# One pair of edge tiles fewer in the tensor product and relational layers of a four-layer graph network

**Profile.** The page is one execution under the profiler, slowest core; times in us unless marked ns, Lnnn a source line. Parts: engine busy times, 40 slices in busy tenths (PEclk is TensorE's granted clock), DMA queues, the critical chain, the costliest instruction groups (busy, mean ns, idle before and its releaser), DMA issues. The chain is left out here.

```text
span 1574.1 us, 19539 instructions
## 1 busy us (share of the span) xinstructions
PE 1444.5 (92%) x5495; PEld 782.3 (50%) x5495; DVE 1014.1 (64%) x1968; ACT 615.4 (39%) x1531; POOL 846.3 (54%) x1009
## 2 busy tenths in 40 slices
PE   5987778979999999997998998999999979999995
PEld 3873224756666666675444444444444334434441
DVE  8868965549888888886744022689634248994341
ACT  2458994447777777772100111553000036310000
POOL 3777751147777777751043000347577725557774
PEclk9999999999999999998999999999999999999999
DMA  7000040044444444461900000149977724776776
GB/s 267 22 26 30 28 36 18 21 114 123 128 123 124 124 122 122 124 194 41 341 1 1 1 0 1 54 175 342 335 210 209 203 55 160 256 278 197 210 209 184
DMA packets 139354, 204.92 MB, mean 130 GB/s; under 512 B 72608, under 2 KB 74144, under 8 KB 139296
## 3 DMA queue, kind: packets, MB, share of 16 engines
q0 software_dynamic: 40832, 124.59, 27.0%
q1 hardware_dynamic: 98144, 79.54, 16.2%
q10 hardware_dynamic: 320, 0.07, 0.0%
HBM read 147.31 MB, written 56.83 MB: 130 GB/s over the span
## 5 line engine op out<-in xcount | busy, mean ns | idle before, releaser
L1587 DVE SCALAR_TENSOR_TENSOR counts_by_dst<-ps,comp,counts_by_dst 128x512 f32<-128x512 f32 x336 | 222.3, 743 | 32.4 <-ACT counts_by_src L1632 30.8
L1672 PE MATMUL ps<-basis,h_cols 128*128 128x512 f32 x512 | 223.6, 599 | 1.5 <-PEq L1267 1.5
L1166 ACT ACTIVATE hot_y<-hot,slot 128x128 f32<-128x128 f32 x608 | 184.9, 388 | 0.1
L1063 POOL DMA_INDIRECT h_cols<-up_table,nodes x152 | 147.9, 973 | 44.0 <-issue 22.8
L1228 PEld LDWEIGHTS ps<-hot_y,msg 128*128 128x128 f32 x1216 | 158.8, 196 | 21.2 <-issue 1.0
L764 POOL TENSOR_TENSOR rstd<-rstd,minus_half 128x1 f32<-128x1 f32 x32 | 17.4, 542 | 271.5 <-DVE rstd L755 271.5
L1228 PE MATMUL ps<-hot_y,msg 128*128 128x128 f32 x1216 | 161.4, 276 | 0.0
L1672 PEld LDWEIGHTS ps<-basis,h_cols 128*128 128x128 f32 x512 | 98.4, 193 | 124.8 <-issue 121.5
L1114 DVE TENSOR_TENSOR counts_by_dst<-counts_by_dst,ps 128x1024 f32 x77 | 94.0, 1221 | 46.6 <-PE ps L1230 46.4
L1230 PE MATMUL ps<-hot_y,msg 128*128 128x384 f32 x304 | 123.5, 488 | 0.0
L1542 POOL DMA_INDIRECT counts_by_src<-rel_table,list_rows x96 | 91.2, 950 | 52.7 <-issue 25.9
(11 more groups left out here) (302 smaller groups left out, 2561.8 us busy)
## 6 DMA issues: line engine op xcount, KB each, us to landing
rel_table<-counts_by_dst SPq DMA_DIRECT2D x16, 1024.0 KB, 6.2
rel_table<-counts_by_dst SPq DMA_DIRECT2D x8, 1280.0 KB, 6.5
rel_table<-counts_by_src SPq DMA_DIRECT2D x4, 2048.0 KB
basis<-in_L_gnn_basis SPq DMA_DIRECT2D x8, 1024.0 KB, 11.1
rel_table<-counts_by_dst SPq DMA_DIRECT2D x8, 768.0 KB, 3.5
edge_slots<-zeros SPq DMA_DIRECT2D x10, 512.0 KB, 4.7
hidden<-edge_slots SPq DMA_DIRECT2D x76, 64.0 KB, 2.4
weights<-in_L_gnn_W SPq DMA_DIRECT2D x4, 1024.0 KB, 14.0
```

What stands on the lines that cost most here:

```text
L1063: pool.indirect_dma_start(out=G[:, r, q, :], out_offset=None, in_=v.up_table, in_offset=bass.IndirectOffsetOnAxis(ap=nodes[r][:, q:q + 1], ...
L1166: last = act.activation(hot_y[b][:, q, m, :], hot[r][:, q, :], ACT.Copy, scale=slot[r][:, q, 4 + m:5 + m])
L1587: dve.scalar_tensor_tensor(row, ps[:, 4 * (t % 2) + b, :], comp[:, layer, k:k + 1], row, ALU.mult, ALU.add).then_inc(dve_mix, 1)
L1672: last = pe.matmul(ps[:, 4 * (t % 2) + b, :], hT[:, k, t * P:(t + 1) * P], basis[:, b, k, :], start=(k == 0), stop=(k == KT - 1))
```

**Timings so far.**

| what | value |
|---|---|
| median of 3 runs | 1573.73 us (1573.67 to 1574.66) |
| the profiled execution's time, its span | 1575.8 us, 1574.1 us |
| PE busy | 1444.5 us (92%) |
| DVE busy | 1014.1 us (64%) |
| POOL busy | 846.3 us (54%) |
| ACT busy | 615.4 us (39%) |
| mean granted TensorE clock | 0.979 |

**Reference program.**

```python
# layer 1, tensor product: per edge a small MLP gives 4 x 128 path weights
tpw = h @ W_mlp4 / jnp.sqrt(jnp.float32(W_mlp4.shape[0]))
w1, w2, w3, w4 = jnp.split(tpw, 4, axis=-1)
s0 = x0[sender]
s1 = x1[sender]
p1 = w1 * s0 * y0
p2 = (w2 * s0)[:, :, None] * y1[:, None, :]
p3 = w3[:, :, None] * s1 * y0[:, None, :]
p4 = w4 * jnp.einsum('eum,em->eu', s1, y1) / SQRT3
msg0 = jax.ops.segment_sum(m0, receiver, num_segments=num_nodes)
msg1 = jax.ops.segment_sum(m1, receiver, num_segments=num_nodes)
...
# layer 3, relational, run twice (relu after the first)
hb = jnp.einsum('nd,bdo->bno', h, basis)
coef = comp[etypes]
m = coef[:, 0, None] * hb[0][src]
for b in range(1, basis.shape[0]):
    m = m + coef[:, b, None] * hb[b][src]
m = m * norm[:, None]
agg = jax.ops.segment_sum(m, dst, num_segments=n)
out = agg + bias + h @ loop_w
```

**Patch.** Of each bin's pairs at most 255 slots are left over, so all bins together take at most (E + 8 x 255) / 256 pairs, rounded down: 75. The tensor product and the relational layers go over 75 pairs; the front stage, the arrays and the list of pairs keep 76. The tensor product's four-pair loop turns 18 times as before, and three pairs instead of four are written out behind it. Its loads of slots still fill all four buffers in the last turn, and the queue waits for the one that no pair uses before it loads the next layer's weights.

```diff
@@ class Shapes
+        self.USED = (self.E + self.BINS * (2 * P - 1)) // (2 * P)
+        assert self.USED <= self.PAIRS
@@ tensor_product_block
-    z, BINS, KT, N, D, PAIRS, ROW, HID = v.z, v.BINS, v.KT, v.N, v.D, v.PAIRS, v.ROW, v.HID
+    z, BINS, KT, N, D, PAIRS, ROW, HID = v.z, v.BINS, v.KT, v.N, v.D, v.z.USED, v.ROW, v.HID
...
-        STEPS = PAIRS // RING
-        LAST = STEPS - 1
+        LAST = (PAIRS - 1) // RING
+        TAIL = PAIRS - RING * LAST
+        assert RING * (LAST + 1) <= v.PAIRS
...
-            for r in range(RING):
-                pair(LAST, r, r + AHEAD < RING)
+            for r in range(TAIL):
+                pair(LAST, r, r + AHEAD < TAIL)
...
+            for r in range(TAIL, RING):
+                sp.wait_ge(slot_in[r], 32 * (LAST + 1))
             for n, name in enumerate(("L2_gnn_W1_0", "L2_gnn_W1_1", "L2_gnn_W2_0", "L2_gnn_W2_1")):
...
-            for r in range(RING):
+            for r in range(TAIL):
                 pair(LAST, r, at[r])
             last_bin = dve.value_load(v.tile_bin[0:1, PAIRS:PAIRS + 1], min_val=0, max_val=BINS - 1)
-            add_sums(PAIRS, last_bin, 1)
+            add_sums(PAIRS, last_bin, 1 - PAIRS % 2)
...
-            for r in range(RING):
-                pair(LAST, r, r + AHEAD < RING, r + 1 < RING)
+            for r in range(TAIL):
+                pair(LAST, r, r + AHEAD < TAIL, r + 1 < TAIL)
@@ relational_layer
-    z, BINS, KT, N, D, TILES, PAIRS = v.z, v.BINS, v.KT, v.N, v.D, v.TILES, v.PAIRS
+    z, BINS, KT, N, D, PAIRS = v.z, v.BINS, v.KT, v.N, v.D, v.z.USED
+    TILES = 2 * PAIRS
...
-    assert TILES == HOT_STEPS * HOTS + HOTS // 2 and PAIRS % BANKS_SET == 0 and EARLY % 4 == 0
+    assert 0 < TILES - HOT_STEPS * HOTS and EARLY % 4 == 0
...
-        one_hots(HOT_STEPS, HOTS // 2)
+        one_hots(HOT_STEPS, TILES - HOT_STEPS * HOTS)
```

**Outcome.** Faster: a run takes 0.7% less time than it did.

The changed kernel took 1564.4 us (median of 4 runs, 1563.16 to 1565.13) where the kernel before took 1574.2 us (median of 4 runs beside it): 9.8 us less, ratio 0.993 with a 95% interval of 0.9918 to 0.9942, which is 9.1 to 12.9 us less. The two profiled executions have spans of 1561.5 and 1574.1 us, 12.6 us apart; 1.9 us of that arose ahead of the loop that the change touches, where the two kernels are the same.

The account below looks back on a forecast made before the run. TensorE was taken to bound the product loop, and the last arrivals of gathered rows the relational layers' ends. 4.84 + 2.83 + 2.80 = 10.5 us off 1573.7 gives 1563.2 us; predicted 1563.3, range 1561.3 to 1565.8.

Parts of the forecast that it names:

- The loop is bound by TensorE, so a pair is worth one spacing of 4.84 us: Tensor product loop: TensorE, busy 358.24 of 361.50 us, sets the pace; one pair fewer saves 4.84 us.
- The pair that goes is a full one, and the two cheaper ones at the end stay: Pairs written out behind the product loop: two cheaper ones remain, so the dropped one is full, 4.84 us.
- The added wait for the unused slot and the earlier need of the weights cost nothing: Queue ahead of four 1 MB weight loads: delay of a few us, needed only after mixing and norm; saves no time.
- Each relational layer ends one arrival earlier, 2.83 and 2.80 us: End of both relational layers: the last arrival of gathered rows goes, saving TensorE's last group gap, 2.83 and 2.80 us.
- GpSimd's issue sets the pace at the end: End of the relational layers: by GpSimd's back-to-back gather issue alone, each gap would be 2.5 us.
- A fall of TensorE's clock as the strongest way to a slower end: Shifted phases drop TensorE from 2.4 to 1.2 GHz; 30 us of dense work takes 60, giving 1593 us; slower: 0.02.

**Why the prediction was right, with the relational term too small.**

The kernel went from 1574.2 to 1564.4 us. The main cause of these 9.8 us (9.1 to 12.9 by the ratio's interval): one pair that holds no edge fell out of three streams at places where nothing else could fill the time. It took 4.84 us of TensorE in the tensor product loop, and in each relational layer some 2.5 us of GpSimd's gather issue plus 0.5 to 0.7 us of late landing. With one pair fewer in the tensor product alone the kernel took 1572.7 us, with one fewer in the relational layers alone 1569.76 us, against 1576.63 us of the kernel before on the same chip. The prediction was 10.4 us less, 1563.3 us with a range of 1561.3 to 1565.8 (its own sum gives 1563.2).

- **The loop is bound by TensorE, so a pair is worth one spacing of 4.84 us.** Right. Behind the tenth add the spacing is 4.845 us with 75 pairs and with 76. With one pair fewer in the product alone the loop was 4.9 us shorter; with 72 pairs instead of 75 in the product it was 15.5 us shorter, three spacings and 1.0 us of a faster start. Between the profiles of the kernel before and of the changed kernel the loop differs by only 3.9 us. The changed kernel's first ten pairs took 0.9 us more, at a granted clock of 0.66 from 338 to 348 us where the kernel before had 0.83. Loops of 75 and of 76 pairs show both starts in other runs, so this belongs to no part of the change.
- **The pair that goes is a full one, and the two cheaper ones at the end stay.** Right. VectorE's last add of sums comes 8.3 us after the third last in both kernels.
- **The added wait for the unused slot and the earlier need of the weights cost nothing.** Right. From the loop's last sum to the next layer's first projection it took 61.0 us before and 60.6 us after, and 60.0 us with 72 pairs.
- **Each relational layer ends one arrival earlier, 2.83 and 2.80 us.** The mechanism was right, the term was mis-sized: 5.6 us were forecast for both layers, and the traces show 2.8 and 3.5 us between the two profiles, 6.3 us, and 3.5 and 3.5 us, 7.0 us, between two kernels that ran on one chip with 76 and 75 pairs in these layers. The step that failed was to read the price from the last gap between two groups. Those gaps of the kernel before scatter, 3.34, 3.39 and 2.80 us in layer 1; the first two lie between these groups and the one at 1560.31 us:

```profile
1553.58 1.98 PE L1696 MATMUL ps<-h_rows,hot 128*128 128x512 f32 x4 [1.11 <-DMA h_rows<-rel_table,list_rows]
...
1556.92 1.98 PE L1696 MATMUL ps<-h_rows,hot 128*128 128x512 f32 x4 [1.36 <-DMA h_rows<-rel_table,list_rows]
```

GpSimd issues a pair in 2.5 us, but where all 256 rows are row 0 the pairs land about 3.2 us apart, so the delay grows from one padding pair to the next. In layer 1 of the changed kernel the second gather of each of its three padding pairs starts at 1539.32, 1541.83 and 1544.33 us, and TensorE's groups on them at 1544.06, 1547.31 and 1550.46 us: 4.7, 5.5 and 6.1 us later. The chain of waits shows the last landing, first of the kernel before, then of the changed one (start us, us, what):

```profile
1556.27 6.71 DMA h_rows<-rel_table,list_rows
1562.98 0.13 issue
1563.11 1.99 PE ps L1696 x4
```

```profile
1544.33 6.01 DMA h_rows<-rel_table,list_rows
1550.34 0.13 issue
1550.46 1.99 PE ps L1702 x4
```

The last landing takes 6.71 us for the fourth of four padding pairs and 6.01 us for the third of three. So the pair is worth 2.5 + 0.7 = 3.2 us here, and the remaining 0.3 us of layer 1's 3.5 lie ahead of the last gather. In layer 0 the last gather starts 2.4 us earlier in its layer and its group follows after 6.12 us instead of 6.59. One such difference lies within the scatter of the landings: with 75 pairs that group came 6.1 to 8.1 us after the last gather in different runs. What carries the reading is that with different rows for the padding pairs the growth is gone: the last landing took 3.69 us (of 75 pairs) and 3.62 us (of 76, on another chip), and a pair was then worth 2.4 and 2.6 us, the issue and nothing more.

- **GpSimd's issue sets the pace at the end.** Only a lower bound in the prediction, and right as such. The Trainium skill, Perfetto Trace Analysis, section What "DMA-bound" means, names the case in which the issuing engine's track is solid DMA slices and the window shows descriptor generation, not the movement of data. By that rule, the traces agree where the rows differ (0.95 us for a gather and 0.30 us between two, 2.5 us for a pair in two layers), and do not where all rows are one: there the landings are slower than the issue.
- **A fall of TensorE's clock as the strongest way to a slower end.** A long one did not come: the mean granted clock was 0.979 before and 0.98 after. A short one did, near the end of layer 0 of the changed kernel, at 0.50 from 1250.3 to 1253.5 us:

```profile
1249.21 2.86 PE L1702 MATMUL ps<-weights,w_up 128*128 128x512 f32 x4 [1.89 <-DMA weights<-rel_table,list_rows]
1251.86 4.69 PE L1702 MATMUL ps<-h_rows,hot 128*128 128x512 f32 x8
```

Three groups took 2.86 us, and 4.69 us for two, instead of 1.98 each. It cost nothing, as the last group still waited 1.00 us for its rows.

The terms as the traces show them, 4.84 + 6.3 = 11.1 us, exceed the forecast sum of 10.5 us by less than the interval of the measurement can tell; the ratio gives 11.0 us, the medians 9.8 us. That the medians lie nearer to the forecast than the traces do is scatter and no merit of the sum.

**What to carry to other kernels.**

Padding that is put last in a stream is paid in full at the end of that stage, at the rate of whichever engine is the limit there, so what a dropped item is worth is read per stage: the steady spacing where the engine is saturated, the issue pace plus the shrinkage of the last landing where a queue is. A gap between two last arrivals is one draw from a scattered pile-up; the time from the last issue to the last arrival, compared with that of ordinary items (6.7 us against some 4), says how much more there is to gain. Padding entries of an index list need not all be zero: different rows instead of row 0 made this kernel a further 5.3 us shorter over two layers, about as much as the dropped pair's issue there.

**What the runs showed of the hardware.**

- Indirect gathers of 128 rows of 2 KB that all read the same row are slower than gathers of different rows. In layer 1 of the changed kernel a pair of them came every 3.15 to 3.25 us, in the kernel with 72 pairs in the product, on another chip, every 3.7 us at the end (512 KB in 3.2 us is 164 GB/s), while pairs of different rows kept up with the issue of 2.5 us (210 GB/s). From the last gather's start to its landing in layer 1 it was 6.0 to 8.0 us against 3.6 to 3.7 us. How far this differs from chip to chip and how far from run to run is open, as each kernel was profiled once. A late landing alone does not tell of a repeated row: in the kernel before, twelve gathers from 1118 to 1135 us, beside the loads of the next matrices, landed after a median of 6.2 us.
- The Trainium skill, DMA: Bandwidth & Descriptors, section Anatomy of one DMA, fits one DMA from GpSimd by 2.0 us plus its bytes over 436 GB/s. For a gather of 256 KB this gives an estimate of 2.6 us. The traces agree only where the issue is left out: in the kernel before the least time to landing was 3.3 us and the median 3.8 us, counted from the start of the 0.95 us of issue, which leaves some 2.4 and 2.9 us behind it. With a repeated row the whole took up to 8.0 us, far from the estimate. The measured times decide.
- With 72 pairs in the product, TensorE waited 1.57 and 2.29 us ahead of two matmul groups near the end of layer 0; its granted clock was then 0.50 from 1243 to 1249 us, and groups of four took 2.79 and 3.78 us instead of 1.98. In layer 1 of the same run waits of 1.72 to 1.88 us were not followed by that, and all groups took 1.98 us.
